# Soft mixture of experts beside differential attention on eight cores: first transfers through one queue, another order of two products, and another split of one subtraction

## The chip, the cores and the metric

The kernel runs on 8 cores of one Trainium2 chip, the same program on each, with the tokens shared out: each core owns 512 of the 4096 tokens. Nothing is exchanged between cores. The time is the device time in microseconds (us) of the slowest core. A core has five engines, each with its own in-order stream of instructions, which wait for each other through semaphores: TensorE (PE in the profile), VectorE (DVE), ScalarE (ACT), GpSimd (POOL) and SyncE (SP, which only issues transfers here).

## The reference

Cut to what matters. x has 16 x 256 tokens of 128 features.

```python
xn = layernorm(x)
x + attention(xn) + soft_moe(xn)

def attention(x):                       # 16 heads of 64, two score maps each
    q1, q2, k1, k2, v1, v2 = projections of x with Wq, Wk, Wv
    a1 = softmax(causal(q1 @ k1.T / 8)); a2 = softmax(causal(q2 @ k2.T / 8))
    lam = exp(lq1 . lk1) - exp(lq2 . lk2) + 0.8
    return ((a1 @ v1 - lam * (a2 @ v2)) * 0.2) @ Wo

def soft_moe(x):                        # 64 experts of 32 slots
    logits = (x @ phi_w.T + phi_b).reshape(t, z, 64, 32)
    D = softmax(logits, axis=3)         # over the slots of an expert: dispatch
    C = softmax(logits, axis=2)         # over the experts: combine
    X = clip(D.T @ x)                   # summed over ALL tokens
    X = tanh(normalised(X))
    Y = X @ expert_w + expert_b
    return C @ Y
```

The sum over all tokens in X is why every core computes the logits and the dispatch softmax of all 4096 tokens, and the rest (attention, combine) for its own 512 alone.

## The kernel before

Every engine's program is written out by hand around one counter, the step n. The 2048 slots are cut in four quarters of 512 and the tokens in 32 tiles of 128, which gives 128 steps; a step is one tile by one quarter. The first 16 steps (N0) are the core's own four tiles in all quarters; their logits are kept (comb) for the combine softmax. For each step the work is:

- TensorE: logits, three matmuls of 512 columns (the helper product3, lines 164 to 166: high and low parts of both operands) into one of two banks of ps_l (up to step EARLY = 18 a third bank helps);
- VectorE: the maximum over each expert's 32 slots (gmax, or gneg, L1060 and L1063);
- the subtraction of that maximum, in one of three ways. Through TensorE (via_pe): a matmul adds the negated maximum to the bank (shift, L524), and ScalarE takes the exponential straight from the bank. Through GpSimd (via_pool): ScalarE first copies the logits to disp (L825), GpSimd subtracts there (L355). Otherwise VectorE subtracts from the bank into disp (L1070);
- ScalarE: the exponential (L841); VectorE: the sum (dsum, L1077) and, for two steps together, its inverse (L1087);
- GpSimd: the multiplication with the inverse (normalise, L404), and TensorE: the dispatch product into ps_x (L540; two recorded instructions each). It comes LAG = 5 steps after its logits.

disp has R = 8 buffers. A bank may take the next logits when its last reader is done: the exponential with via_pe, the copy with via_pool, VectorE's subtraction otherwise.

Beside the steps runs attention, in 16 windows of eight steps (WIN): window w, place i holds for example the transposes of the probabilities (i = 0, L585), the scores (i = 1, L556), the product with v (i = 3, L599), projections for the next unit (odd windows, i = 4 to 6). GpSimd normalises half of the scores (i = 5, L410) and makes the low part of the next weights, of v at i = 7 of an odd window, of the projections at i = 7 of an even one. VectorE's maxima and sums for the combine softmax (L1151, L1161) lie in windows 3 to 12.

In TensorE's loop a step is: attention's part, other small work, dispatch(n - 5), logits(n + 1), shift(n). At the very start TensorE runs warm-up matmuls on the mask (warm_up, L700), then transposes the first tokens (L497), then projects (L164). Ahead of these ScalarE makes the high part of the weights (L787) and GpSimd first subtracts phi's last row (L362, which waits for both parts of phi's first quarter) and then makes the low part of the weights (L337). The first transfers are x's own tiles, the weights and lqk on SP's queue, and the two parts of phi's first quarter on ScalarE's queue. phi_end (a row of 512 per quarter) and lqk are each one row in memory that a transfer writes to all 128 partitions.

Of the kernel before, what the change touches and what calls it, by code (L numbers as in the profile page):

```python
# [19 lines left out]
P = 128  # L20
NCORES = 8
NB, S, D = 16, 256, 128
# [70 lines left out]


def via_pool(n):
    return n % 2 == 1 and N0 <= n < E_STEP and (n - 1) % (2 * WIN) != 2 * WIN - 2


def via_pe(n):
    return n % 4 == 0 and n < 80 or n < N0  # L100


def by_dve(n):
# [65 lines left out]
def build(nc, x, x_own_t, w, lqk, phi_tb, phi_end, expert_w, expert_b, out):  # L169
    with ExitStack() as ctx:  # L170
# [95 lines left out]
        def quarter(j):  # L266
            return slice(j * BK, (j + 1) * BK)
# [19 lines left out]
        @block.sync  # L287
        def _(sp):
            def load_weights(u):

                wait(sp, wo_lo, u - 1)
                wait(sp, v_lo, u - 1)
                sp.dma_start(raw(u), w[u]).then_inc(w_in[u % 2], 16)

            def load_experts(c):
                sp.dma_start(ew[c % 2][:], expert_w[c]).then_inc(ew_in[c % 2], 16)

            sp.dma_start(xn[:, 0:OWN, :], x[:, 0:OWN, :]).then_inc(x_in0, 16)
            sp.dma_start(w_raw[:, 0, 0:W_QK], w[0, :, 0:W_QK]).then_inc(w_in[0], 16)
            sp.dma_start(lq, lqk.partition_broadcast(P)).then_inc(lqk_in, 16)  # L300
            for j in range(1, NQ):
                sp.dma_start(phi_raw[:, quarter(j)], phi_tb[:, quarter(j)]).then_inc(phi_in[j], 16)
                sp.dma_start(phi_last[:, quarter(j)], phi_end[quarter(j)].partition_broadcast(P)).then_inc(phi_in[j], 16)
                if j == 1:
                    sp.dma_start(w_raw[:, 0, W_QK:], w[0, :, W_QK:]).then_inc(w_rest_in, 16)
            sp.dma_start(xn[:, OWN:4 * OWN, :], x[:, OWN:4 * OWN, :]).then_inc(x_in1, 16)
            sp.dma_start(xn[:, 4 * OWN:, :], x[:, 4 * OWN:, :]).then_inc(x_in2, 16)

            sp.wait_ge(ones_set, 2)
            for part in xT:  # L310
                row = f32(part[D - 1:D, columns(0)]).unsqueeze(1).to_broadcast([1, NXG - 1, PT])
                sp.dma_start(f32(part[D - 1:D, PT:]).rearrange("p (g c) -> p g c", c=PT), row).then_inc(ones_in, 16)
            load_weights(1)
            per_tile = expert_b.rearrange("(t r) h -> r t h", r=QT)
            for r in range(QT):
                sp.dma_start(eb[NP_ * r:NP_ * (r + 1)], per_tile[r].partition_broadcast(NP_)).then_inc(eb_in, 16)

            sp.wait_ge(phi_lo, NQ)
            for c in range(2):
                load_experts(c)  # L320
            for u in range(2, NU):
                load_weights(u)
            sp.wait_ge(xq_mm, 1)
            sp.dma_start(xres, x_own_t).then_inc(xres_in, 16)
            for c in range(2, NQ):

                sp.wait_ge(y_mm, c - 1)
                load_experts(c)
            sp.wait_ge(res_done, 1)
            sp.dma_start(out, xres).then_inc(out_in, 16)  # L330
            sp.wait_ge(out_in, 16)
# [151 lines left out]
        def _(pe):  # L483
# [217 lines left out]
                              mask[:].unsqueeze(1).to_broadcast([P, 2, S]), start=True, stop=True)  # L701

            pe.wait_ge(s_const, 4)
            warm_up(36)
            transpose_tokens(0, 0)
            warm_up(5)
            for i, k in enumerate((1, 2)):
# [8 lines left out]
            for n in range(LAST_STEP):  # L716
                if n >= OFF:
                    attend(*window(n))
                for g in range(1, NXG):
                    if n == X_STEP[g]:  # L720
                        transpose_tokens(g, x_bank(g))
                for j in range(SLOTS_A):
                    if n == SLOT_STEP[j]:
                        transpose_slots(j, 2)
                    if n == HIDDEN_STEP[j]:
                        transpose_hidden(j, 2)
                    if n == EXPERT_STEP[j]:
                        experts(j, 1)
                mix(some(MIX_BESIDE.get(n, 0)))
                dispatch(n - LAG)  # L730
                if n == 0:
                    logits(1)
                    project(0, 3, 1)
                    logits(2)
                elif n <= EARLY - 2:
                    logits(n + 2)
                elif EARLY <= n < STEPS - 1:
                    logits(n + 1)
                shift(n)

            def last_slots(side, k):
# [40 lines left out]
        def _(act):  # L782
# [172 lines left out]
                act.wait_ge(phi_sub, j + 1)  # L955
                nc.scalar.activation(phiT[0][:, quarter(j)], phi_raw[:, quarter(j)], ACT.Copy).then_inc(phi_hi, 1)

            act.dma_start(phi_raw[:, quarter(0)], phi_tb[:, quarter(0)]).then_inc(phi_in[0], 16)
            act.dma_start(phi_last[:, quarter(0)], phi_end[quarter(0)].partition_broadcast(P)).then_inc(phi_in[0], 16)
            act.wait_ge(warm, 1)  # L960
            nc.scalar.activation(spare[:], spare[:], ACT.Sqrt)
            act.wait_ge(ln, 1)
# [316 lines left out]
def declare(nc):  # L1279

    def given(name, *shape):
        return nc.dram_tensor(name, shape, F32, kind="ExternalInput").ap()

    out = nc.dram_tensor("out_t", (D, PT), F32, kind="ExternalOutput").ap()
    build(nc, given("x", P, NTT, D), given("x_own_t", D, PT), given("w", NU, P, W_QK + W_V + W_O), given("lqk", 4, DH),
          given("phi_tb", D, NS_), given("phi_end", NS_), given("expert_w", NQ, D, EB * D), given("expert_b", NE, D), out)


# [33 lines left out]
```

## Time and profile before

| | |
|---|---|
| median of 3 runs | 395.9 us (394.56 to 397.79) |
| the profiled execution | 396.64 us |
| its span on the slowest core (6) | 394.8 us |
| spans of the eight cores | 392.2 to 394.8 us |
| busy on core 6 | TensorE 375.1, VectorE 320.3, GpSimd 293.4, ScalarE 280.5 us |
| moved on core 6 | 14.20 MB |

The median is of whole runs; the rows further down are of the one profiled execution, and the span is what its first and last instruction enclose. Busy times of an engine overlap with others', and a matmul's end is modelled, so of TensorE the starts say more than the shares.

### The profile page before, as it was taken

The numbers are of one execution on the slowest core, as the hardware profiler recorded it, in microseconds if no ns is written. First come the engines' busy times: TensorE is split into PE (matmuls) and PEld (weight loads), VectorE is DVE, ScalarE is ACT, GpSimd is POOL, SyncE is SP. The second block draws the span as 40 slices with busy tenths as digits, with TensorE's granted clock in tenths as the row PEclk, the third lists the DMA queues.
The fourth block names the chain that finished last, engine by engine and source line by source line (L and its number), as shares of the span: only waits on it lengthen the run. The fifth ranks groups of instructions, "written<-read, shape, count | busy, mean of one in ns | idle before, by whom it ended". The sixth has DMA issues, their size and how long they took to land.

```text
span 394.8 us, 6647 instructions; the slowest of 8 cores (392.2 to 394.8 us)
## 1 busy us (share of the span) xinstructions
PE 375.1 (95%) x1921; PEld 242.0 (61%) x1921; DVE 320.3 (81%) x846; ACT 280.5 (71%) x740; POOL 293.4 (74%) x299
## 2 busy tenths in 40 slices
PE   7778899989999999999999999999999999999996
PEld 3455566556666766676667666666657666576543
DVE  0569677957897999979997899989887998778951
ACT  1678769597867976597868885896949498636621
POOL 2338957899988969898899879997988676524420
PEclk9898999999999999999999999999999999999999
DMA  7990600000100010001000010002000000600000
GB/s 118 292 221 13 259 2 1 1 2 0 48 0 2 1 46 2 0 1 49 1 2 1 9 40 0 2 2 73 1 2 1 2 1 2 213 2 0 2 0 27
DMA packets 6062, 14.20 MB, mean 36 GB/s; under 512 B 510, under 2 KB 2814, under 8 KB 5388
## 3 DMA queue, kind: packets, MB, share of 16 engines
q1 hardware_dynamic: 5740, 13.27, 11.7%
q10 hardware_dynamic: 288, 0.52, 0.7%
q8 instruction: 16, 0.26, 0.3%
q14 instruction: 18, 0.15, 0.1%
HBM read 13.50 MB, written 0.26 MB: 35 GB/s over the span
## 4 chain that ended last, share of the span: by engine, by line
PE 41%; DVE 24%; ACT 12%; POOL 12%; issue 8%; DMA 2%; DVEq 0%; ACTq 0%
PE ps_x L540 12%; POOL disp L404 5%; DVE dsum L1077 4%; DVE e L1128 3%; PE ps_l L164 3%; DVE gmax L1063 3%; PE ps_out L669 3%; PE ps_l L166 3%; PE ps_l L165 3%; PE ps_a L556 3%; DVE disp L1070 2%; PE ps_o L599 2%; ACT e L875 2%; DMA xn<-x 2%; DVE cstat_by_quarter L1161 2%
## 5 line engine op out<-in xcount | busy, mean ns | idle before, releaser
L404 POOL TENSOR_TENSOR disp<-disp,dinv 128x512 f32<-128x512 f32 x127 | 132.0, 1063 | 38.4 <-DVE dinv L1087 38.2
L540 PE MATMUL ps_x<-disp,xn 128*128 128x512 f32 x256 | 135.2, 611 | 4.7 <-POOL disp L404 4.2
L164 PE MATMUL ps_l<-phiT,xT 128*128 128x512 f32 x122 | 92.3, 757 | 3.4 <-ACT disp L841 3.4
L1077 DVE TENSOR_REDUCE dsum<-disp 128x16 f32<-128x512 f32 x128 | 86.6, 678 | 7.8 <-ACT disp L841 7.6
L841 ACT ACTIVATE disp<-disp 128x512 f32<-128x512 f32 x96 | 60.5, 631 | 17.2 <-POOL disp L355 14.7
L875 ACT ACTIVATE e<-e,neg_max 128x256 f32<-128x256 f32 (+1 forms) x128 | 56.6, 448 | 14.2 <-DVE neg_max L1128 14.0
L355 POOL TENSOR_TENSOR disp<-disp,gmax 128x512 f32<-128x512 f32 x40 | 42.1, 1054 | 21.9 <-DVE gmax L1063 21.6
L540 PEld LDWEIGHTS ps_x<-disp,xn 128*128 128x128 f32 x256 | 41.6, 189 | 19.1 <-POOL disp L404 8.2
L166 PE MATMUL ps_l<-phiT,xT 128*128 128x512 f32 x122 | 48.5, 397 | 0.0
L165 PE MATMUL ps_l<-phiT,xT 128*128 128x512 f32 x122 | 48.4, 396 | 0.0
L1063 DVE TENSOR_REDUCE gmax<-ps_l 128x16 f32<-128x512 f32 x56 | 37.6, 672 | 12.6 <-PE ps_l L166 12.0
L164 PEld LDWEIGHTS ps_l<-phiT,xT 128*128 128x128 f32 x122 | 23.2, 190 | 37.2 <-issue 36.2
L825 ACT ACTIVATE disp<-ps_l 128x512 f32<-128x512 f32 x39 | 23.3, 598 | 28.4 <-PE ps_l L166 28.3
L416 POOL TENSOR_TENSOR comb<-comb,cstat 128x512 f32<-128x512 f32 x32 | 41.1, 1292 | 0.0
L1128 DVE CUSTOM_DVE_ANT_0 e<-ps_a,mask 128x256 f32<-128x256 f32 (+1 forms) x128 | 38.1, 344 | 1.4 <-PE ps_a L556 1.4
L165 PEld LDWEIGHTS ps_l<-phiT,xT 128*128 128x128 f32 x122 | 23.3, 191 | 25.6 <-issue 25.2
L1070 DVE TENSOR_TENSOR disp<-ps_l,gmax 128x512 f32<-128x512 f32 x56 | 38.1, 681 | 0.0
L1063 DVE TENSOR_REDUCE gmax<-disp 128x16 f32<-128x512 f32 x40 | 27.1, 679 | 2.8 <-ACT disp L825 2.6
L889 ACT ACTIVATE pT<-ps_a 128x512 f32<-128x512 f32 x48 | 25.4, 617 | 4.8 <-PE ps_a L585 4.8
L410 POOL TENSOR_TENSOR e<-e,inv 128x1024 f32<-128x1024 f32 x15 | 28.5, 1899 | 0.0
L556 PE MATMUL ps_a<-qk 64*128 64x128 f32 (+1 forms) x256 | 26.6, 338 | 0.4 <-ACT pT L889 0.3
L556 PEld LDWEIGHTS ps_a<-qk 64*128 64x128 f32 x256 | 22.1, 186 | 7.6 <-issue 5.2
(152 smaller groups left out, 708.7 us busy)
## 6 DMA issues: line engine op xcount, KB each, us to landing
w_raw<-w SPq DMA_DIRECT2D x7, 448.0 KB, 3.3
phi_raw<-expert_w SPq DMA_DIRECT2D x2, 1024.0 KB, 5.7
phi_last<-expert_w SPq DMA_DIRECT2D x2, 1024.0 KB, 6.5
xn<-x SPq DMA_DIRECT2D x1, 1024.0 KB, 15.9
eb<-expert_b SPq DMA_DIRECT2D x4, 256.0 KB, 12.6
phi_raw<-phi_tb SPq DMA_DIRECT2D x3, 256.0 KB, 7.6
phi_last<-phi_end SPq DMA_DIRECT2D x3, 256.0 KB, 8.7
xn<-x SPq DMA_DIRECT2D x1, 768.0 KB, 12.4
```

The source lines that it names most:

```text
L164: pe.matmul(out, w_hi, m_hi, start=start, stop=False, skip_group_check=True)
L165: pe.matmul(out, w_hi, m_lo, start=False, stop=False, skip_group_check=True)
L166: return pe.matmul(out, w_lo, m_hi, start=False, stop=stop, skip_group_check=True)
L404: nc.gpsimd.tensor_tensor(part, part, dinv[:, n % R, :].unsqueeze(2).to_broadcast([P, EB, NP_]), ALU.mult).then_inc(d_norm, 1)
L540: pe.matmul(ps_x[:, 0, :], xn[:, t, :], disp[:, n % R, :], start=opens(n), stop=closes(n)).then_inc(xt_mm, 1)
L556: return pe.matmul(to, queries, keys, start=(i, tile) in ((0, 1), (1, 0), (1, 1)), stop=True, skip_group_check=True)
L841: nc.scalar.activation(part, src, ACT.Exp).then_inc(d_exp, 1)
L875: ins = nc.scalar.activation(dst, dst, ACT.Exp, bias=neg_max[:, c:c + 1], scale=-1.0, accum_out=total[:, c:c + 1])
L1063: nc.vector.tensor_reduce(gmax[:, n % R, :], by_expert(src), AX.X, ALU.max).then_inc(g_done, 1)
L1070: nc.vector.tensor_tensor(by_expert(disp[:, n % R, :]), by_expert(logits_copy(n) if copied(n) else bank(n)), gmax[:, n % R, :].unsqueeze(2 ...
L1077: nc.vector.tensor_reduce(dsum[:, n % R, :], by_expert(disp[:, n % R, :]), AX.X, ALU.add).then_inc(d_sum, 1)
L1128: nc.vector.tensor_tensor_reduce(out=dst, in0=part, in1=here, scale=-1.0, scalar=HIGHEST, op0=ALU.add, op1=ALU.min, accum_out=neg_max[:, c ...
```

## The change

Six edits:

- The two transfers of phi's first quarter go from ScalarE's queue to SP's, behind x and ahead of the weights.
- warm_up ahead of the first transposes has 28 matmuls, not 36.
- via_pool takes every odd step from 16 to 106; before, 31, 47, 63, 79 and 95 were left to VectorE.
- via_pe, beyond the first 16 steps, takes 48, 52, 56, 60, 64 and 68; before, all multiples of four from 16 to 76. The other ten go to VectorE.
- From step 18 on TensorE issues logits(n + 1) before dispatch(n - 5), not after it.
- lqk and phi_end are given in memory once for each of the 128 partitions, so that their transfers read 128 different rows.

```diff
--- before.py
+++ after.py
@@ -93,11 +93,11 @@
 
 
 def via_pool(n):
-    return n % 2 == 1 and N0 <= n < E_STEP and (n - 1) % (2 * WIN) != 2 * WIN - 2
+    return n % 2 == 1 and N0 <= n < E_STEP
 
 
 def via_pe(n):
-    return n % 4 == 0 and n < 80 or n < N0
+    return n % 4 == 0 and 48 <= n < 72 or n < N0
 
 
 def by_dve(n):
@@ -296,11 +296,13 @@
                 sp.dma_start(ew[c % 2][:], expert_w[c]).then_inc(ew_in[c % 2], 16)
 
             sp.dma_start(xn[:, 0:OWN, :], x[:, 0:OWN, :]).then_inc(x_in0, 16)
+            sp.dma_start(phi_raw[:, quarter(0)], phi_tb[:, quarter(0)]).then_inc(phi_in[0], 16)
+            sp.dma_start(phi_last[:, quarter(0)], phi_end[:, quarter(0)]).then_inc(phi_in[0], 16)
             sp.dma_start(w_raw[:, 0, 0:W_QK], w[0, :, 0:W_QK]).then_inc(w_in[0], 16)
-            sp.dma_start(lq, lqk.partition_broadcast(P)).then_inc(lqk_in, 16)
+            sp.dma_start(lq, lqk).then_inc(lqk_in, 16)
             for j in range(1, NQ):
                 sp.dma_start(phi_raw[:, quarter(j)], phi_tb[:, quarter(j)]).then_inc(phi_in[j], 16)
-                sp.dma_start(phi_last[:, quarter(j)], phi_end[quarter(j)].partition_broadcast(P)).then_inc(phi_in[j], 16)
+                sp.dma_start(phi_last[:, quarter(j)], phi_end[:, quarter(j)]).then_inc(phi_in[j], 16)
                 if j == 1:
                     sp.dma_start(w_raw[:, 0, W_QK:], w[0, :, W_QK:]).then_inc(w_rest_in, 16)
             sp.dma_start(xn[:, OWN:4 * OWN, :], x[:, OWN:4 * OWN, :]).then_inc(x_in1, 16)
@@ -701,7 +703,7 @@
                               mask[:].unsqueeze(1).to_broadcast([P, 2, S]), start=True, stop=True)
 
             pe.wait_ge(s_const, 4)
-            warm_up(36)
+            warm_up(28)
             transpose_tokens(0, 0)
             warm_up(5)
             for i, k in enumerate((1, 2)):
@@ -727,7 +729,8 @@
                     if n == EXPERT_STEP[j]:
                         experts(j, 1)
                 mix(some(MIX_BESIDE.get(n, 0)))
-                dispatch(n - LAG)
+                if n < EARLY:
+                    dispatch(n - LAG)
                 if n == 0:
                     logits(1)
                     project(0, 3, 1)
@@ -736,6 +739,8 @@
                     logits(n + 2)
                 elif EARLY <= n < STEPS - 1:
                     logits(n + 1)
+                if n >= EARLY:
+                    dispatch(n - LAG)
                 shift(n)
 
             def last_slots(side, k):
@@ -955,8 +960,6 @@
                 act.wait_ge(phi_sub, j + 1)
                 nc.scalar.activation(phiT[0][:, quarter(j)], phi_raw[:, quarter(j)], ACT.Copy).then_inc(phi_hi, 1)
 
-            act.dma_start(phi_raw[:, quarter(0)], phi_tb[:, quarter(0)]).then_inc(phi_in[0], 16)
-            act.dma_start(phi_last[:, quarter(0)], phi_end[quarter(0)].partition_broadcast(P)).then_inc(phi_in[0], 16)
             act.wait_ge(warm, 1)
             nc.scalar.activation(spare[:], spare[:], ACT.Sqrt)
             act.wait_ge(ln, 1)
@@ -1282,8 +1285,8 @@
         return nc.dram_tensor(name, shape, F32, kind="ExternalInput").ap()
 
     out = nc.dram_tensor("out_t", (D, PT), F32, kind="ExternalOutput").ap()
-    build(nc, given("x", P, NTT, D), given("x_own_t", D, PT), given("w", NU, P, W_QK + W_V + W_O), given("lqk", 4, DH),
-          given("phi_tb", D, NS_), given("phi_end", NS_), given("expert_w", NQ, D, EB * D), given("expert_b", NE, D), out)
+    build(nc, given("x", P, NTT, D), given("x_own_t", D, PT), given("w", NU, P, W_QK + W_V + W_O), given("lqk", P, 4, DH),
+          given("phi_tb", D, NS_), given("phi_end", P, NS_), given("expert_w", NQ, D, EB * D), given("expert_b", NE, D), out)
 
 
 def kernel(L0_attn_x, L0_attn_Wq, L0_attn_Wk, L0_attn_Wv, L0_attn_Wo, L0_attn_lq1, L0_attn_lk1, L0_attn_lq2,
@@ -1303,9 +1306,9 @@
     x = a(L0_attn_x).reshape(NTT, P, D)
     shared = {
         "w": np.ascontiguousarray(w),
-        "lqk": np.stack([a(L0_attn_lq1), a(L0_attn_lk1), a(L0_attn_lq2), a(L0_attn_lk2)]),
+        "lqk": np.tile(np.stack([a(L0_attn_lq1), a(L0_attn_lk1), a(L0_attn_lq2), a(L0_attn_lk2)]), (P, 1, 1)),
         "phi_tb": np.concatenate([a(L0_ffn_phi_w).T[:D - 1], a(L0_ffn_phi_b)[None]]),
-        "phi_end": np.ascontiguousarray(a(L0_ffn_phi_w)[:, D - 1]),
+        "phi_end": np.tile(a(L0_ffn_phi_w)[:, D - 1], (P, 1)),
         "expert_w": np.ascontiguousarray(a(L0_ffn_expert_w).reshape(NQ, EB, D, D).transpose(0, 2, 1, 3).reshape(NQ, D, EB * D)),
         "expert_b": np.ascontiguousarray(a(L0_ffn_expert_b)),
     }
```

What stands in a row at the start, on SP's queue, before:

```order
1 L298 DMA xn<-x 128x512
2 L299 DMA w_raw<-w 128x512
3 L300 DMA xslot<-lqk 128x256
4 L302 DMA phi_raw<-phi_tb 128x512
5 L303 DMA phi_last<-phi_end 128x512
6 L305 DMA w_raw<-w 128x384
```

and now (w_raw is the weights' buffer, phi_raw and phi_last the two parts of a quarter of phi):

```order
1 L298 DMA xn<-x 128x512
2 L299 DMA phi_raw<-phi_tb 128x512
3 L300 DMA phi_last<-phi_end 128x512
4 L301 DMA w_raw<-w 128x512
5 L302 DMA xslot<-lqk 128x256
6 L304 DMA phi_raw<-phi_tb 128x512
```

Two transfers came in between x and the weights; the weights went from second to fourth place.

TensorE in steps 52 and 53, before. The row with gneg is the shift of step 52, the three rows ahead of it are the logits of step 53, the last three those of step 54:

```order
379 L540 MATMUL ps_x<-disp,xn 128x512
380 L164 MATMUL ps_l<-phiT,xT 128x512
381 L165 MATMUL ps_l<-phiT,xT 128x512
382 L166 MATMUL ps_l<-phiT,xT 128x512
383 L524 MATMUL ps_l<-gneg,ident_r 128x512
384 L636 MATMUL ps_a<-ident_r,comb 128x128 x4
385 L540 MATMUL ps_x<-disp,xn 128x512
386 L164 MATMUL ps_l<-phiT,xT 128x512
387 L165 MATMUL ps_l<-phiT,xT 128x512
388 L166 MATMUL ps_l<-phiT,xT 128x512
```

and now:

```order
371 L164 MATMUL ps_l<-phiT,xT 128x512
372 L165 MATMUL ps_l<-phiT,xT 128x512
373 L166 MATMUL ps_l<-phiT,xT 128x512
374 L542 MATMUL ps_x<-disp,xn 128x512
375 L526 MATMUL ps_l<-gneg,ident_r 128x512
376 L638 MATMUL ps_a<-ident_r,comb 128x128 x4
377 L164 MATMUL ps_l<-phiT,xT 128x512
378 L165 MATMUL ps_l<-phiT,xT 128x512
379 L166 MATMUL ps_l<-phiT,xT 128x512
380 L542 MATMUL ps_x<-disp,xn 128x512
```

Each dispatch product moved behind the logits, so between the shift and the next logits into its bank there is one dispatch product less.

VectorE around step 32, before (gneg is the negated maximum for the shift, dsum the sum of step 30):

```order
232 L1087 RECIPROCAL dinv<-dsum 128x32
233 L1060 TENSOR_REDUCE gneg<-ps_l 128x16
234 L1077 TENSOR_REDUCE dsum<-disp 128x16
235 L1161 TENSOR_REDUCE cstat_by_quarter<-comb 128x32
236 L1077 TENSOR_REDUCE dsum<-disp 128x16
```

and now:

```order
238 L1090 RECIPROCAL dinv<-dsum 128x32
239 L1066 TENSOR_REDUCE gmax<-ps_l 128x16
240 L1080 TENSOR_REDUCE dsum<-disp 128x16
241 L1073 TENSOR_TENSOR disp<-ps_l,gmax 128x512
242 L1164 TENSOR_REDUCE cstat_by_quarter<-comb 128x32
243 L1080 TENSOR_REDUCE dsum<-disp 128x16
```

One subtraction over 512 columns came in; the same happens at the nine other steps.

## Rows read from the trace of the kernel before

**Rows 1.** The page, busy time by engine and shares of the ending chain.
```profile
PE 375.1 (95%) x1921; PEld 242.0 (61%) x1921; DVE 320.3 (81%) x846; ACT 280.5 (71%) x740; POOL 293.4 (74%) x299
...
PE 41%; DVE 24%; ACT 12%; POOL 12%; issue 8%; DMA 2%; DVEq 0%; ACTq 0%
```

**Rows 2.** Timeline of core 6 around step 52: start, duration, engine, line, operation, tiles.
```profile
166.86 0.38 PE L524 MATMUL ps_l<-gneg,ident_r 128*128 128x512 f32 x1
...
167.07 0.60 PE L636 MATMUL ps_a<-ident_r,comb 128*128 128x128 f32 x4
...
167.51 1.02 PE L540 MATMUL ps_x<-disp,xn 128*128 128x512 f32 x2
167.55 0.59 ACT L841 ACTIVATE disp<-ps_l 128x512 f32<-128x512 f32 x1
...
168.60 0.39 PE L165 MATMUL ps_l<-phiT,xT 128*128 128x512 f32 x1
...
168.83 0.40 PE L166 MATMUL ps_l<-phiT,xT 128*128 128x512 f32 x1
```

**Rows 3.** Stretches: length, then busy of PE, PEld, DVE, ACT, POOL, clock, DMA.
```profile
114.00:134.70 20.70, 20.21 (x106) 13.45 (x105) 17.86 (x46) 16.12 (x45) 19.02 (x18) 1.00 0.01 2
134.70:156.50 21.80, 21.42 (x104) 13.93 (x103) 21.62 (x51) 17.41 (x46) 18.63 (x19) 1.00 0.07 21
...
199.60:220.50 20.90, 20.90 (x115) 14.28 (x114) 17.42 (x44) 16.58 (x46) 20.90 (x20) 1.00 0.00 1
```

**Rows 4.** Timeline of core 6: x's statistics, first projection, maximum of step 12.
```profile
9.38 0.87 DVE L1017 BATCH_NORM_STATS2 stats<-xn 128x6 f32<-128x128 f32 x4 [8.53 <-DMA xn<-x]
...
15.91 0.79 PE L164 MATMUL ps_a<-xs,a_w 128*128 128x512 f32 x1
...
54.22 0.67 DVE L1060 TENSOR_REDUCE gneg<-comb 128x16 fp32r<-128x512 f32 x1
```

**Rows 5.** Timeline of core 7, the same places, warm-up, weights' low part and transposes.
```profile
2.02 9.24 PE L700 MATMUL ps_out<-mask 128*128 128x512 bf16 x36 [2.02 <-POOL mask L441]
...
5.07 0.87 DVE L1017 BATCH_NORM_STATS2 stats<-xn 128x6 f32<-128x128 f32 x4 [4.22 <-DMA xn<-x]
...
10.60 1.27 POOL L337 TENSOR_TENSOR a_w<-w_raw,a_w 128x512 fp32r<-128x512 f32 x1
...
11.11 0.60 PE L497 MATMUL ps_a<-ident_r,xn 128*128 128x128 f32 x4
...
13.12 0.50 PE L164 MATMUL ps_a<-xs,a_w 128*128 128x512 f32 x1 [0.33 <-DVE xs L1046]
...
51.89 0.67 DVE L1060 TENSOR_REDUCE gneg<-comb 128x16 fp32r<-128x512 f32 x1
```

**Rows 6.** Spans of three cores.
```profile
core 5: 393.5 us, clock 0.996
core 6: 394.8 us, clock 0.990
core 7: 392.5 us, clock 0.996
```

**Rows 7.** Transfers of core 6, then 7: KB, us from issue (1.17) to landing.
```profile
phi_last<-phi_end ACTq DMA_DIRECT2D x1, 256.0 KB, 10.9
w_raw<-w SPq DMA_DIRECT2D x1, 256.0 KB, 10.6
...
phi_last<-phi_end ACTq DMA_DIRECT2D x1, 256.0 KB, 8.0
```

**Rows 8.** Groups on the page: busy, mean ns of one, idle before, releaser.
```profile
L540 PE MATMUL ps_x<-disp,xn 128*128 128x512 f32 x256 | 135.2, 611 | 4.7 <-POOL disp L404 4.2
...
L355 POOL TENSOR_TENSOR disp<-disp,gmax 128x512 f32<-128x512 f32 x40 | 42.1, 1054 | 21.9 <-DVE gmax L1063 21.6
...
L1070 DVE TENSOR_TENSOR disp<-ps_l,gmax 128x512 f32<-128x512 f32 x56 | 38.1, 681 | 0.0
```

**Rows 9.** Timeline of core 6, TensorE, step 21.
```profile
81.16 1.13 PE L540 MATMUL ps_x<-disp,xn 128*128 128x512 f32 x2 [1.55 <-POOL disp L404]
```

## The prediction

> **What bounds the kernel now.** I read the page first for the shares, then the spans of the cores, the first 16 us of two cores, the stretches of eight steps, and last single rows. The page gives 394.8 us of span on the slowest core and 95% busy for TensorE, 81% for VectorE, 74% for GpSimd; the chain that ended last is spread, 41% TensorE, 24% VectorE, 12% GpSimd [rows 1]. A busy share of TensorE says little because the ends of matmuls are modelled, so I go by starts. From the dispatch product at 167.51 to the second of the three logits matmuls at 168.60 are 1.09 us, and the third follows 0.23 later [rows 2]: the dispatch product costs 1.09 - 0.23 = 0.86 us, a logits product 3 x 0.23 = 0.69, together 1.55 us a step, and between them nothing is idle. In the steady part TensorE is the bound, nearly back to back.
>
> It is not alone. By stretches of eight steps [rows 3]: from 134.7 to 156.5 us VectorE is busy 21.62 of 21.8 us; from 199.6 to 220.5 GpSimd is busy 20.90 of 20.9; from 114.0 to 134.7 VectorE has 20.7 - 17.86 = 2.8 us free. So work taken from TensorE gives time back only where VectorE and GpSimd have room, and work put on them costs only where they have none.
>
> The start is different. The metric is the slowest core, and the eight don't start alike. On core 6 the first x tile is there at 9.4 us and the first projection runs at 15.91 [rows 4]; on core 7 x is there at 5.1, but TensorE runs its warm-up from 2.02 for 9.24 us, and the transposes wait for its end: 11.11, first projection 13.12 [rows 5]. At step 12 core 6 is at 54.22 and core 7 at 51.89, and the spans end 394.8 against 392.5 [rows 4 to 6]: of a lead of 2.8 us at the first projection 2.3 are left at step 12 (0.82 of it), and those 2.3 reach the end whole. A microsecond at the start is thus worth 0.8 at the end of that core, but the slowest core gains only down to the next one: core 5 stands at 393.5 [rows 6].
>
> **The change, part by part.** The sum is made against the profiled execution: 396.64 us, that is 394.8 of span and 1.8 around it. The median shown, 395.9, is 0.7 below, and the difference is carried over to it.
>
> *First transfers and warm-up.* All first transfers now go through SP's queue: x, both parts of phi's first quarter, the weights, lqk; the broadcasts from one row become full reads of the same size. ScalarE no longer issues two. Before, all four that matter had landed on core 6 by 1.17 + 10.9 = 12.1 us, the weights at 11.8 [rows 7]. With the weights last of the four in one queue the late bound for them is that same 12.1: then the high part (0.6, an estimate from ScalarE's copy-like pass of the same size, 0.59, [rows 2]) and the low part (1.27, [rows 5]), so a first projection at 14.0, 1.9 before today's. The early bound is the warm-up: eight fewer at 0.21 us (the slot of a matmul as wide, [rows 2]) to 0.257 us (9.24 / 36, [rows 5]) end it 1.7 to 2.1 earlier, so core 7 goes to 11.1 to 11.4, and core 6, if x is there in time as on core 7, to 11.4 too, 4.5 earlier. On core 7 the transfers are down by 1.17 + 8.0 = 9.2 [rows 7] and 1.9 later is 11.1: warm-up and weights come out together, nothing more is late. At the end that gives core 6 394.8 - 0.82 x 1.9 = 393.2 to 394.8 - 0.82 x 4.5 = 391.1, core 7 392.5 - 1.7 = 390.8, core 5 393.5 - 1.7 = 391.8 (a shorter warm-up alone). The slowest is at 391.8 to 393.2: -1.6 to -3.0 us. I take -2.5, nearer to the gain, because x no longer shares the DMA engines with phi. The transfers behind (phi's later quarters, the rest of x) move the same bytes and are asked for a few microseconds earlier; that they are late then is a rival.
>
> Core 6's x took until 9.4 us for its 256 KB while two queues were served side by side [rows 4, 7]. The Trainium skill (DMA: Bandwidth & Descriptors, "Queues, rings and completion order") says the same of the mechanism: SP and ScalarE each own a ring on the same 16 engines, an engine takes turns between rings, and within a ring descriptors start in order. By that rule x gets earlier and the weights, now fourth, later: it is the condition of the rival on the weights, and the late bound above is what it would make.
>
> *Shifts that leave TensorE.* The rule for the maximum through TensorE shrinks from n % 4 == 0 up to 80 to 48 to 68: ten steps (16 to 44, 72, 76) lose the shift product and get a subtraction on VectorE. A shift takes a slot of 0.21 us, from its start at 166.86 to the next one at 167.07 [rows 2]. Ten are 2.1 us; those at 44 and 76 lie where VectorE has no room, so eight count: -1.7.
>
> *Subtractions.* VectorE gets ten of 0.68 us and loses five (31, 47, 63, 79, 95), which GpSimd now does at 1.05 us, with a copy on ScalarE each [rows 8]. In 134.7 to 156.5 it is one in, one out: even. In 114.0 to 134.7 it is two more, 1.4 us into 2.8 free [rows 3]. Before that four more, with one out. The bounds are 0 and 3 net subtractions where VectorE leads (2.0 us); I take +0.6, since the row with no room is even. GpSimd's five are 5.3 us spread over five stretches, none of them the full one of [rows 3]; taken at 0, and 1.05 each if the cover is gone. ScalarE's copies (it is 71% busy) at 0.
>
> *Logits ahead of the dispatch product.* From step 18 on, TensorE issues the logits of n+1 before the dispatch product of n-5. The sum of work is the same, and two dispatch products lie between successive uses of a bank as before. What changes is that TensorE has 0.69 us of work to do while it waits for GpSimd's normalised tile: the wait at 81.16 (1.55 us, [rows 9]) shrinks by up to that. The group of the dispatch product shows 4.2 us of such waits [rows 8], and the longest four are at most 0.69 each here; the bounds are 0 and 4 x 0.69 = 2.8, and I take half, -1.4, since part of what is won is waited for on GpSimd again.
>
> It has a price. A bank with a shift is free only after its exponential. Around step 52 the shift starts at 166.86 and the exponential of that bank ends at 167.55 + 0.59 = 168.14, 1.28 us later; shift, transposes (0.21 and 4 x 0.11) and the dispatch product (0.86) fill 1.51 us before the next logits want the bank, so nothing is seen of it [rows 2]. Now the dispatch product stands ahead of the shift and only the transposes lie between: 1.28 - 0.65 = 0.6 us idle at step 54's logits, and the same 16 steps on, after the shift of 68. After 48, 56, 60 and 64 the next step opens with twelve transposes (12 x 0.11 = 1.3 us) or two projections (6 x 0.23 = 1.4), which cover it. So +1.2; the bounds are 0 (the exponential waits less for ScalarE) and 6 x 1.07 = 6.4 (1.28 - 0.21 each), if those covers too were gone.
>
> **Sum.** -2.5 - 1.7 + 0.6 - 1.4 + 1.2 = -3.8 us: 392.8 for an execution like the profiled one, and 392.1 against the median.
>
> **The rivals.** *Everything is gained:* -3.0 at the start, -2.1 for the shifts, -2.8 for the waits, no new idle time: -7.9, 388.0. For it: TensorE is back to back, so each slot saved moves all behind it. Against: VectorE at 21.62 of 21.8 [rows 3] takes the lead in every second stretch.
>
> *Nothing at the start:* if x is late on some core whatever the queue, or the weights wait behind phi until the old time, the slowest core keeps its 15.9 and the rest gives -1.3: 394.6. For it: 9.4 us for a first tile has no cause in the rows that is the queue's alone; on core 7 the same program had it at 5.1.
>
> *VectorE becomes the bound in steps 16 to 47 (slower):* seven subtractions net there; if none is covered, 7 x 0.68 = 4.8, with the two idle stretches 1.2, no shift gain, no waits gained and -1.6 at the start: +4.4, 400.3. It decides from the point at which more than the 2.8 us free in 114.0 to 134.7 is asked for; two subtractions ask 1.4, so a delay of 1.4 more from the stretch before would do it.
>
> **Chances.** Forecast 0.45 (390.5 to 394.5), all gained 0.25 (387.5 to 390.5), nothing at the start 0.18 (394 to 396.5), VectorE 0.12 (396 to 401). 387.5 to 397 leaves out a little over 1 in 10; it takes in the bounds of the start (1.4 us) and of the waits. A measurement of this kernel tells about 1%, 4 us, from no change: faster by more takes the lower part of the forecast and the second case, 0.43; slower by more needs most of the last, 0.07; the rest 0.50.
>
> **What the profile after would show.** Right: first projection at 11 to 14 us on every core and the spans within 1.5 us of each other; logits ahead of dispatch with no idle time at the product of the dispatch but some 0.6 us ahead of the logits at steps 54 and 70; VectorE still with idle time in steps 25 to 40. Wrong: x or the weights landing after 10 us; VectorE over 99% busy in two stretches in a row before step 48; ScalarE waiting for GpSimd's subtraction at the five new steps.

## The result and the profile after

The changed kernel took 395.24 us in the median (393.14 the fastest) where the kernel before took 396.67 on the same chip: a ratio of 0.9953, with an interval of 0.9939 to 0.9967. It is faster by 0.47%, and the forecast was 1.0%: right in sign, about twice too large. The medians, here and below, are of all runs, but ratios and every other comparison leave out the runs in which one half of the chip was disturbed.

The page's busy times and shares of the ending chain, after:

```profile
PE 370.6 (94%) x1903; PEld 238.6 (61%) x1903; DVE 322.3 (82%) x851; ACT 283.8 (72%) x745; POOL 298.2 (76%) x304
...
PE 49%; DVE 17%; POOL 13%; ACT 11%; issue 8%; DVEq 0%; ACTq 0%; POOLq 0%
```

Against [rows 1] TensorE has 4.5 us less to do, and every other engine more: VectorE 2.0, ScalarE 3.3, GpSimd 4.8. Of its instructions 18 are gone, ten shifts and eight of the warm-up. The work moved as planned. The span of the slowest core fell only from 394.8 to 393.2 us. Spans of four cores after, which answer to [rows 6]:

```profile
core 0: 393.2 us, clock 0.996
core 1: 390.6 us, clock 0.996
...
core 3: 393.2 us, clock 0.996
...
core 7: 391.4 us, clock 0.996
```

There are two groups: cores 0, 3 and 5 at 393.2, the five others at 390.6 to 391.4. The start tells them apart. Timeline of TensorE and VectorE on core 1:

```profile
2.02 7.74 PE L702 MATMUL ps_out<-mask 128*128 128x512 bf16 x28 [2.02 <-POOL mask L443]
...
3.59 0.87 DVE L1020 BATCH_NORM_STATS2 stats<-xn 128x6 f32<-128x128 f32 x4 [2.73 <-DMA xn<-x]
...
9.60 0.60 PE L499 MATMUL ps_a<-ident_r,xn 128*128 128x128 f32 x4
...
11.61 0.50 PE L164 MATMUL ps_a<-xs,a_w 128*128 128x512 f32 x1 [0.33 <-DVE xs L1049]
...
49.07 0.67 DVE L1063 TENSOR_REDUCE gneg<-comb 128x16 fp32r<-128x512 f32 x1
```

The same places on core 3:

```profile
2.02 9.02 PE L702 MATMUL ps_out<-mask 128*128 128x512 bf16 x28 [2.02 <-POOL mask L443]
...
3.74 0.87 DVE L1020 BATCH_NORM_STATS2 stats<-xn 128x6 f32<-128x128 f32 x4 [2.88 <-DMA xn<-x]
...
10.88 0.60 PE L499 MATMUL ps_a<-ident_r,xn 128*128 128x128 f32 x4
...
12.89 0.50 PE L164 MATMUL ps_a<-xs,a_w 128*128 128x512 f32 x1 [0.33 <-DVE xs L1049]
...
51.68 0.67 DVE L1063 TENSOR_REDUCE gneg<-comb 128x16 fp32r<-128x512 f32 x1
```

x is there before 3.8 us on both, where core 6 had it at 9.38 [rows 4] and core 7 at 5.07 [rows 5]; the first projection runs at 11.61 and 12.89, where it ran at 15.91 and 13.12. The lateness of x is gone. The 1.28 us between the two cores at the first projection are those of the warm-up (7.74 against 9.02 us for the same 28 matmuls). But at step 12 they are 2.61 us apart. Something more happens in between, and the stretches show it. Core 3, then core 1, from 38 us on (columns as in [rows 3], the clock is the third last):

```profile
38.00:41.80 3.80, 1.94 (x15) 1.56 (x14) 2.16 (x7) 3.76 (x9) 3.31 (x9) 1.00 0.99 254
41.80:45.20 3.40, 3.40 (x9) 1.78 (x9) 1.27 (x2) 0.34 (x1) 3.40 (x5) 0.51 0.94 357
```

```profile
25.60:29.00 3.40, 3.38 (x7) 2.10 (x7) 3.40 (x17) 2.64 (x11) 3.15 (x4) 0.50 0.41 75
38.00:41.80 3.80, 2.25 (x12) 1.49 (x11) 2.58 (x7) 3.00 (x7) 3.46 (x8) 1.00 0.93 351
41.80:45.20 3.40, 3.40 (x23) 2.32 (x23) 2.04 (x8) 1.09 (x2) 3.40 (x5) 1.00 0.03 13
```

Each core has one stretch of 3.4 us at half the clock (0.5, 1.2 GHz) after the warm-up. On core 1 it lies at 25.6 to 29.0, on core 3 at 41.8 to 45.2, where TensorE gets 9 records done instead of 23. From the maximum of step 10 to that of step 11 it is 5.57 us on core 3 and 3.74 on core 1: 1.8 us, which no later step gives back. Cores 0 and 5 have the late one too, the five others the early one. In nineteen runs the slowest core was at 393.0 to 393.6 in eighteen, and at 391.4 in the one run that was timed at 393.14. The other runs have no trace, only spans, but these fall into the same two groups, so the slowest core of this kernel is as a rule one with the late stretch, whatever else is gained.

From step 12 on the cores of the kernel before agree with each other within 0.3 us, and so do those of the changed kernel, so the steady part can be read more finely than the time of the whole. I took the start of VectorE's maximum in each step, and the time between chosen steps (a number worked out from two rows of the same line; the length for before is core 6's, for after core 3's):

| steps | before | after |
|---|---|---|
| 12 to 17 | 16.31 | 16.73 |
| 17 to 25 | 20.92 | 22.26 |
| 25 to 33 | 22.59 | 21.48 |
| 33 to 41 | 20.63 | 19.96 |
| 41 to 49 | 21.83 | 21.90 |
| 49 to 65 | 43.08 | 42.90 |
| 65 to 73 | 20.94 | 22.07 |
| 73 to 81 | 23.79 | 23.76 |
| 81 to 97 | 39.73 | 41.99 |
| 97 to 127 | 86.16 | 83.85 |
| 17 to 127 | 299.66 | 300.16 |

What was forecast as a gain of 1.3 us in the steady part is a loss of 0.9 (0.4 up to step 17, 0.5 after). It isn't that nothing happened: by the table 4.1 us are won in 25 to 41 and 97 to 127, and 4.7 are lost in 17 to 25, 65 to 73 and 81 to 97. But much of that is a swing at two of the cuts, since the new split changes what stands ahead of the maximum in VectorE's queue: from step 25 to 26 it is 0.85 us instead of 2.34, and from 97 to 98 0.85 instead of 2.60. With these two cuts one step later, 17 to 26 and 26 to 41 are 0.15 and 0.3 us shorter than before, 81 to 98 is 0.5 longer and 98 to 127 0.6 shorter. The 1.1 us lost in 65 to 73 stand. In the stretches of core 3 that answer to [rows 3] (steps 33 to 41, 41 to 49 and 65 to 73), and for most of 81 to 89:

```profile
112.10:132.10 20.00, 19.15 (x101) 12.72 (x100) 18.88 (x47) 16.14 (x45) 18.66 (x18) 1.00 0.00 1
132.10:154.00 21.90, 20.58 (x97) 12.96 (x96) 21.71 (x50) 16.73 (x45) 18.53 (x18) 1.00 0.08 21
196.90:219.00 22.10, 21.76 (x120) 15.07 (x119) 18.03 (x46) 17.57 (x47) 22.10 (x21) 1.00 0.00 1
241.50:261.90 20.40, 19.95 (x104) 13.20 (x105) 18.95 (x46) 16.04 (x43) 20.40 (x20) 1.00 0.00 1
```

VectorE's full stretch (41 to 49) is as full and as long as it was: 21.71 of 21.9 against 21.62 of 21.8 [rows 3]. The stretch that was full on GpSimd, 20.90 of 20.9, is full again but 22.1 long, with 21 records instead of 20: 1.1 to 1.2 us longer, about what one more subtraction of 1.05 us would make it. And there is a second one, 81 to 89, with GpSimd busy 20.40 of 20.4.

Groups of the page after that answer to [rows 8], with the two that took over the waits:

```profile
L542 PE MATMUL ps_x<-disp,xn 128*128 128x512 f32 x256 | 131.4, 597 | 3.9 <-POOL disp L406 3.4
L1080 DVE TENSOR_REDUCE dsum<-disp 128x16 f32<-128x512 f32 x128 | 86.9, 680 | 16.8 <-ACT disp L846 16.5
L846 ACT ACTIVATE disp<-disp 128x512 f32<-128x512 f32 x106 | 66.6, 629 | 24.5 <-POOL disp L357 23.1
...
L164 PE MATMUL ps_l<-phiT,xT 128*128 128x512 f32 x122 | 63.4, 520 | 6.4 <-ACT disp L846 4.0
L357 POOL TENSOR_TENSOR disp<-disp,gmax 128x512 f32<-128x512 f32 x45 | 47.2, 1049 | 21.2 <-DVE gmax L1066 21.2
```

The dispatch product's waits went from 4.7 to 3.9 us, far less than half of them; the logits' waits rose from 3.4 (before, not shown above) to 6.4; ScalarE's exponential now waits 23.1 us for GpSimd's subtraction (14.7 before), and VectorE's sum 16.5 us for the exponential (7.6 before).

### The profile page after: what moved, and what is told of

The parts are those of the page before. It is cut to its first block, busy times and chain, and to the rows that moved or that the text cites. A ratio compares the mean times of both kernels' runs of the same rounds, so it can differ in the third digit from the quotient of the medians.

```text
span 393.2 us, 6631 instructions; the slowest of 8 cores (390.6 to 393.2 us)
## 1 busy us (share of the span) xinstructions
PE 370.6 (94%) x1903; PEld 238.6 (61%) x1903; DVE 322.3 (82%) x851; ACT 283.8 (72%) x745; POOL 298.2 (76%) x304
## 4 chain that ended last, share of the span: by engine, by line
PE 49%; DVE 17%; POOL 13%; ACT 11%; issue 8%; DVEq 0%; ACTq 0%; POOLq 0%
PE ps_x L542 14%; POOL disp L406 5%; PE ps_l L164 5%; PE ps_out L671 4%; PE ps_l L166 3%; PE ps_l L165 3%; PE ps_a L558 3%; DVE e L1131 3%; POOL comb L418 3%; DVE gmax L1066 3%; DVE dsum L1080 3%; PE ps_o L601 3%; POOL disp L357 2%; PE ps_out L702 2%; ACT disp L846 2%
## 5 line engine op out<-in xcount | busy, mean ns | idle before, releaser
L542 PE MATMUL ps_x<-disp,xn 128*128 128x512 f32 x256 | 131.4, 597 | 3.9 <-POOL disp L406 3.4
L1080 DVE TENSOR_REDUCE dsum<-disp 128x16 f32<-128x512 f32 x128 | 86.9, 680 | 16.8 <-ACT disp L846 16.5
L846 ACT ACTIVATE disp<-disp 128x512 f32<-128x512 f32 x106 | 66.6, 629 | 24.5 <-POOL disp L357 23.1
L164 PE MATMUL ps_l<-phiT,xT 128*128 128x512 f32 x122 | 63.4, 520 | 6.4 <-ACT disp L846 4.0
L357 POOL TENSOR_TENSOR disp<-disp,gmax 128x512 f32<-128x512 f32 x45 | 47.2, 1049 | 21.2 <-DVE gmax L1066 21.2
L542 PEld LDWEIGHTS ps_x<-disp,xn 128*128 128x128 f32 x256 | 47.2, 189 | 18.2 <-POOL disp L406 5.8
L166 PE MATMUL ps_l<-phiT,xT 128*128 128x512 f32 x122 | 48.2, 395 | 0.0
L165 PE MATMUL ps_l<-phiT,xT 128*128 128x512 f32 x122 | 48.2, 395 | 0.0
L1066 DVE TENSOR_REDUCE gmax<-ps_l 128x16 f32<-128x512 f32 x61 | 40.6, 665 | 6.3 <-PE ps_l L166 6.1
L1073 DVE TENSOR_TENSOR disp<-ps_l,gmax 128x512 f32<-128x512 f32 x61 | 41.6, 682 | 0.0
L164 PEld LDWEIGHTS ps_l<-phiT,xT 128*128 128x128 f32 x122 | 22.9, 188 | 25.3 <-issue 22.4
L830 ACT ACTIVATE disp<-ps_l 128x512 f32<-128x512 f32 x44 | 25.9, 588 | 7.9 <-PE ps_l L166 7.5
L1066 DVE TENSOR_REDUCE gmax<-disp 128x16 f32<-128x512 f32 x45 | 30.5, 678 | 0.5 <-ACT disp L830 0.5
L558 PE MATMUL ps_a<-qk 64*128 64x128 f32 (+1 forms) x256 | 25.7, 339 | 0.9 <-ACT pT L894 0.9
```

Source lines behind the costliest of these rows:

```text
L164: pe.matmul(out, w_hi, m_hi, start=start, stop=False, skip_group_check=True)
L165: pe.matmul(out, w_hi, m_lo, start=False, stop=False, skip_group_check=True)
L166: return pe.matmul(out, w_lo, m_hi, start=False, stop=stop, skip_group_check=True)
L357: nc.gpsimd.tensor_tensor(by_expert(dst), by_expert(src), gmax[:, n % R, :].unsqueeze(2).to_broadcast([P, EB, NP_]), ALU.subtract).then_in ...
L542: pe.matmul(ps_x[:, 0, :], xn[:, t, :], disp[:, n % R, :], start=opens(n), stop=closes(n)).then_inc(xt_mm, 1)
L558: return pe.matmul(to, queries, keys, start=(i, tile) in ((0, 1), (1, 0), (1, 1)), stop=True, skip_group_check=True)
```

## The experiments

Four kernels cut the change in its three parts: the start, the swap of the two products, and the split of the subtraction. They ran on one chip beside the kernel before, whose median there was 397.42 us. Two numbers are given for each beside the ratio: the median span over all cores of its runs, which is less at the mercy of one core than the slowest (before: 393.1 us), and the length of steps 17 to 127.

**The start alone.** The transfers, full reads and the shorter warm-up:

```diff
             sp.dma_start(xn[:, 0:OWN, :], x[:, 0:OWN, :]).then_inc(x_in0, 16)
+            sp.dma_start(phi_raw[:, quarter(0)], phi_tb[:, quarter(0)]).then_inc(phi_in[0], 16)
+            sp.dma_start(phi_last[:, quarter(0)], phi_end[:, quarter(0)]).then_inc(phi_in[0], 16)
...
-            warm_up(36)
+            warm_up(28)
...
-            act.dma_start(phi_raw[:, quarter(0)], phi_tb[:, quarter(0)]).then_inc(phi_in[0], 16)
-            act.dma_start(phi_last[:, quarter(0)], phi_end[quarter(0)].partition_broadcast(P)).then_inc(phi_in[0], 16)
```

> The kernel before with the first transfers and the shorter warm-up alone (SP's queue for all, full reads, 28 warm-up matmuls); order of the products and split of the subtraction as before. The changed kernel reaches step 17 at 68.4 us against 70.5 and then needs 300.2 us to step 127 against 299.7. Theory 1 (all that was gained is the start, the rest gained nothing): 299.7 +- 0.3 us from step 17 to 127 and a span of 393.2 - 0.9 = 392.2 to 392.5, so faster than the changed kernel by 0.6 to 0.9 us. Theory 2 (the start would be lost again without the other parts, as VectorE or GpSimd are the bound until step 40): steps 17 to 127 take 301 us or more and the span is 394 or more.

Measured: 394.11 us, ratio 0.9898 (0.9873 to 0.9924). The median over the cores is 390.3, 2.8 us under the kernel before. Steps 17 to 127 take 299.76, as before. The slowest core was at 390.7 and 390.8 in two of four runs and at 392.3 in the two others; those two carry the late half clock. Core 2 is the slowest of the profiled run, its stretch:

```profile
41.70:45.10 3.40, 3.40 (x8) 1.62 (x8) 1.28 (x2) 0.19 (x2) 3.40 (x4) 0.50 0.84 325
```

What follows: all that the change gains, and more, is in its start. By the slowest core that is about 4.0 us (the interval of the ratio says 3.0 to 5.0), but four runs in two groups tell no more than that, and the better estimate is the 2.8 us over all cores. How much of it is the queue and how much the warm-up wasn't tried apart.

**The swap alone.** The old start and the old split:

```diff
-                dispatch(n - LAG)
+                if n < EARLY:
+                    dispatch(n - LAG)
...
                     logits(n + 1)
+                if n >= EARLY:
+                    dispatch(n - LAG)
                 shift(n)
```

> The kernel before with the other order alone: logits ahead of the dispatch product from step 18 on. Theory 1 (the order is what brings new idle time: transposes of tokens, banks with a shift): steps 17 to 127 take 301.5 to 304 us, against 299.7 before, and it is slower by 0.5 to 1%; with sixteen steps through TensorE it has at least four waits of 0.5 us or more at the logits after a shift. Theory 2 (the order gains 0.69 us at waits for GpSimd and costs nothing): 297 to 299 us, faster by 0.2 to 0.7%.

Measured: 397.97 us, ratio 1.0009 (0.9992 to 1.0026); median over the cores 393.9, 0.8 more than before. The mean over the same cores is only 0.3 more, and the slowest core of the profiled run reaches step 17 at 72.5 us against 70.5 before, though nothing ahead of step 18 was edited; so the steady part is the firmer reading. Steps 17 to 127 take 299.94 to 301.42 us on seven cores, but 298.63 on core 7. The difference is in steps 17 to 25: 22.72 to 24.22 against 21.66, where the kernel before has 20.92. It has two waits of 0.5 us or more at the logits after a shift, not the four expected, and seven cores lie between the ranges of the two theories. On every core TensorE's logits at step 21 now wait for the bank of step 20's shift. Core 4, then core 7:

```profile
84.67 0.76 PE L164 MATMUL ps_l<-phiT,xT 128*128 128x512 f32 x1 [3.03 <-ACT disp L844]
```

```profile
79.85 0.47 PE L164 MATMUL ps_l<-phiT,xT 128*128 128x512 f32 x1 [3.03 <-ACT disp L844]
```

The stretches around it, core 4, then core 7:

```profile
78.00:83.00 5.00, 3.64 (x23) 2.04 (x22) 2.60 (x11) 1.54 (x6) 4.50 (x9) 1.00 0.00 0
83.00:88.00 5.00, 3.33 (x9) 2.19 (x10) 2.97 (x7) 5.00 (x18) 5.00 (x7) 0.66 0.00 0
```

```profile
73.00:78.00 5.00, 3.82 (x23) 2.04 (x22) 2.77 (x13) 1.36 (x4) 4.50 (x9) 1.00 0.00 0
78.00:83.00 5.00, 3.15 (x18) 2.57 (x19) 2.78 (x6) 5.00 (x19) 5.00 (x7) 1.00 0.02 3
```

The wait is the same 3.03 us on both. On core 4 the clock is at half from 84.3 us on, when the wait is nearly over (0.66 is the mean of a stretch of 5 us), and the first matmul of the logits takes 0.76 instead of 0.47 us. Seven cores of eight have such a stretch between 80.5 and 87.9 us, and pay 1.1 to 2.6 us more in steps 17 to 25. Core 7, with the same wait, kept the full clock. The Trainium skill (TensorE: Matmul & The Clock Gate, "HAM oscillation — how this bites in real kernels") says that idle time between bursts of matmuls puts the array back to its half clock; this trace agrees on seven cores and not on core 7.

The 0.74 us that core 7 pays in steps 17 to 25 are not the price of that wait: with the new split, which has no shift at step 20, the swap costs 0.70 us in the same steps (21.56 to 22.26). There ScalarE copies the sum of steps 12 to 15 out of ps_x, for which it waits for the dispatch product of step 15, and the swap has put this product behind three matmuls of the logits. Start and split, core 3, then the changed kernel, core 3:

```profile
76.57 0.60 ACT L849 ACTIVATE slots<-ps_x 128x512 f32<-128x512 f32 x1 [3.10 <-PE ps_x L542]
```

```profile
77.33 0.60 ACT L852 ACTIVATE slots<-ps_x 128x512 f32<-128x512 f32 x1 [3.79 <-PE ps_x L542]
```

The copy starts 8.23 us after VectorE's maximum of step 17 (68.34) without the swap and 8.92 us after it (68.41) with it. ScalarE's exponentials stand behind it, and the maximum of step 21 is late by the same 0.69 us. Not all of that is kept: from step 17 to 26 core 7 of the swap alone takes 23.42 us, 0.16 more than before. With the old split these are 8.22 us (before, core 6) and 8.93 us (the swap alone, core 7).

Where no clock is lost, the swap is worth 299.66 - 298.63 = 1.0 us: +0.74 in 17 to 25 and +0.50 in 65 to 73, against -0.3 in 33 to 41, -0.35 in 57 to 65 and -1.6 in 97 to 121.

**The split alone.** The old start and order:

```diff
 def via_pool(n):
-    return n % 2 == 1 and N0 <= n < E_STEP and (n - 1) % (2 * WIN) != 2 * WIN - 2
+    return n % 2 == 1 and N0 <= n < E_STEP
...
 def via_pe(n):
-    return n % 4 == 0 and n < 80 or n < N0
+    return n % 4 == 0 and 48 <= n < 72 or n < N0
```

> The kernel before with the other split alone: ten steps from TensorE to VectorE, five from VectorE to GpSimd. Theory 1 (VectorE is the bound in steps 16 to 47, so its seven subtractions more cost there): steps 17 to 49 take 2 us longer than the 86.0 us of before and the token transposes wait for VectorE's maxima; 17 to 127 is 301 to 303. Theory 2 (TensorE's ten slots of 0.21 us come back): 297.5 to 299.5 us.

Measured: 400.62 us, ratio 1.0091 (1.0066 to 1.0116); median over the cores 396.5, 3.4 more than before. It is the part that loses: 0.4 us in steps 12 to 17 and 3.1 in 17 to 127 (302.79). That is the number of theory 1 but not its reason, since steps 17 to 49 take no longer than before.

**The start and the split.** The two edits together, without the swap:

> The changed kernel without the other order of products, that is start and split alone. If the order is what costs, it takes 297.5 to 299.5 us from step 17 to 127 and is faster than the changed kernel by 1 us or more; if the order is what still gains and the split costs, 301 to 303 us and slower than the changed kernel by 1 us or more. If both are worth nothing, within 0.5 us of its 300.2.

Measured: 397.92 us, ratio 1.0013 (0.9997 to 1.0028); median over the cores 393.7, which is 3.4 more than the start alone. Steps 17 to 127 take 302.83. These two parts add up: the split costs the same 3.4 us with either start, and the start gains the same 2.8. The swap on top of these two gives the changed kernel, whose 300.16 are 2.7 less than 302.83: with the new split the swap is worth 2.7 us, with the old one 1.0 or, with the clock lost, less than nothing.

Where the split loses, by stretches (each worked out as in the table above; core 2 of the start, core 3 of the start and split):

| steps | start | start and split | |
|---|---|---|---|
| 17 to 49 | 85.99 | 85.91 | seven of the ten shifts gone, GpSimd new at 31 and 47 |
| 49 to 65 | 43.05 | 43.07 | GpSimd new at 63 |
| 65 to 73 | 20.97 | 22.45 | shift of 72 gone |
| 73 to 81 | 23.79 | 23.65 | shift of 76 gone, GpSimd new at 79 |
| 81 to 89 | 19.94 | 20.82 | nothing edited |
| 89 to 97 | 19.80 | 21.46 | GpSimd new at 95 |
| 97 to 127 | 86.20 | 85.48 | nothing edited |

The shifts that left TensorE in 17 to 49 gained nothing to speak of. The loss begins at 65. The stretch 81 to 97 loses 2.5 us although the only edits near it are GpSimd's subtractions of steps 79 and 95; step 95 shows how. Timeline of the start alone, core 2 (VectorE subtracts for step 95 at 278.31; the maxima of steps 96 and 97 are at 279.17 and 281.49):

```profile
278.31 0.68 DVE L1070 TENSOR_TENSOR disp<-ps_l,gmax 128x512 f32<-128x512 f32 x1
...
279.00 1.89 POOL L412 TENSOR_TENSOR e<-e,inv 128x1024 f32<-128x1024 f32 x1
...
279.17 0.63 DVE L1063 TENSOR_REDUCE gmax<-ps_l 128x16 f32<-128x512 f32 x1
...
279.83 0.63 ACT L843 ACTIVATE disp<-disp 128x512 f32<-128x512 f32 x1
...
280.90 0.68 DVE L1077 TENSOR_REDUCE dsum<-disp 128x16 f32<-128x512 f32 x1
281.49 0.68 DVE L1063 TENSOR_REDUCE gmax<-disp 128x16 f32<-128x512 f32 x1
```

Start and split, core 3 (GpSimd subtracts for step 95 at 283.34, behind its normalisation of the scores; the same maxima are at 281.67 and 285.69):

```profile
281.49 1.90 POOL L412 TENSOR_TENSOR e<-e,inv 128x1024 f32<-128x1024 f32 x1
281.67 0.63 DVE L1063 TENSOR_REDUCE gmax<-ps_l 128x16 f32<-128x512 f32 x1
...
283.34 1.05 POOL L357 TENSOR_TENSOR disp<-disp,gmax 128x512 f32<-128x512 f32 x1
284.42 0.63 ACT L843 ACTIVATE disp<-disp 128x512 f32<-128x512 f32 x1 [1.49 <-POOL disp L357]
285.09 0.69 DVE L1077 TENSOR_REDUCE dsum<-disp 128x16 f32<-128x512 f32 x1 [1.61 <-ACT disp L843]
285.69 0.67 DVE L1063 TENSOR_REDUCE gmax<-disp 128x16 f32<-128x512 f32 x1
```

VectorE's subtraction didn't wait for the scores; GpSimd's stands in its queue behind 1.90 us of them. ScalarE idles 1.49 us, VectorE 1.61, and the maximum of step 97, which stands behind the sum of step 95 on VectorE, comes 4.02 us after that of step 96 instead of 2.32: those 1.7 us are the loss of 89 to 97. Part of it is a swing again: by step 103 0.7 us are given back, which is the row of 97 to 127, and from step 94 to 103 it is 25.34 us against 24.35, so that 1.0 us is the price of step 95. In 81 to 89 GpSimd itself is full, 20.80 of 20.8 us, where it had 0.6 us to spare in the start alone:

```profile
243.40:264.20 20.80, 20.11 (x109) 13.55 (x108) 18.45 (x46) 16.01 (x44) 20.80 (x20) 1.00 0.01 1
```

```profile
241.70:261.70 20.00, 19.52 (x107) 13.15 (x104) 18.52 (x47) 15.85 (x43) 19.41 (x18) 1.00 0.01 1
```

That the 1.0 us at step 95 is lost by GpSimd's place in its own queue is shown. That the 1.5 us of 65 to 73 come from the subtraction of step 63 is argued from GpSimd's full stretch there, and so are the 0.9 us of 81 to 89; the halves of the split weren't run one by one.

## Why the forecast was right or wrong

**The start, -2.5: the mechanism right, the size near.** Measured -2.8 over the cores; by the slowest core, for which the forecast was made, some -4.0, with an interval of -3.0 to -5.0, beyond the stated -1.6 to -3.0. The transfer of x takes 2.8 to 3.5 us on every core of the changed kernel, where it took 4.0 to 9.1 before, and the first projection is at 11.6 to 12.9 us on every core, in the range of 11 to 14 given. The rule of the Trainium skill (DMA: Bandwidth & Descriptors, "Queues, rings and completion order") on turns between rings agrees in kind: the same 256 KB that took 8.6 us on core 6 and 4.3 on core 7 beside a second queue took 3.0 us on core 3 at the head of one; since the broadcasts became full reads in the same edit, the queue's own share isn't shown. The spans were not within 1.5 us of each other but 2.6: the half clock at 41.8 us, which the trace of before also had on cores 2, 4, 5 and 7 at 42 to 47 us, wasn't looked for.

**GpSimd's five subtractions, taken at 0: wrong, and the step that failed.** The forecast named their price if the cover is gone, 1.05 us each, so 5.3, and said that none of the five stretches was the full one of [rows 3]. But step 63 is two steps ahead of that full stretch, and at step 95 the subtraction stands behind the normalisation of the scores: there it cost 1.0 us by itself, the forecast's own price without cover, which is shown. At 31 and 47 no price shows, as 17 to 49 are even. How much of the rest of the loss is GpSimd's, in 65 to 73 (1.5 us) and 81 to 89 (0.9), is argued. The split as a whole cost 3.5 us where +0.6 and -1.7 were forecast for it, -1.1 in all. The sign that the forecast gave for this, ScalarE waiting for GpSimd's subtraction at the new steps, is what step 95 shows, and on the page the wait grew from 14.7 us to 22.4 with the split alone and 23.1 with the whole change.

**Shifts that leave TensorE, -1.7: wrong.** In 17 to 49, seven of them with two of GpSimd's subtractions gave less than 0.1 us. TensorE is busy 4.5 us less than before, the warm-up's share included, but its slots aren't what these steps wait for: with the split alone VectorE's maximum is 0.64 us late at step 25, 0.64 early at step 26 and level with before at step 29. That VectorE would be the bound in steps 16 to 47 (the rival with 0.12) didn't come about either. Its seven subtractions net are six: eight come in at 16 to 44, two go out at 31 and 47.

**Logits ahead of the dispatch product, -1.4 + 1.2: right in kind, wrong in size, with one price left out.** With the new split it gave -2.7 in all. The wait at step 21, 1.55 us in [rows 9] and 1.77 with the start and the split, is 1.08 after:

```profile
79.07 1.12 PE L542 MATMUL ps_x<-disp,xn 128*128 128x512 f32 x2 [1.08 <-POOL disp L406]
```

Over the page the dispatch product's waits for GpSimd fell from 6.6 us (start and split) to 3.4, 3.2 less, which is over the upper bound of 2.8 and not half of it. The new idle time was met. The logits of step 54 and of step 70, after:

```profile
165.09 0.60 ACT L846 ACTIVATE disp<-ps_l 128x512 f32<-128x512 f32 x1 [0.48 <-PE ps_l L526]
...
165.84 0.47 PE L164 MATMUL ps_l<-phiT,xT 128*128 128x512 f32 x1 [0.34 <-ACT disp L846]
...
208.21 0.47 PE L164 MATMUL ps_l<-phiT,xT 128*128 128x512 f32 x1 [0.34 <-ACT disp L846]
```

From the end of the four transposes' slots before to the start there are some 0.5 us each (the row's 0.34 and the modelled rest), where 0.6 each was forecast. Left out was ScalarE's copy of ps_x, which the swap makes 0.69 us late. The forecast took the parts as independent, and they aren't: the swap alone has the 3.03 us wait for the bank of step 20's shift, with the half clock at its end on seven cores; the new split removes just that shift, and no core of the changed kernel has a half clock there. The 1.7 us by which it is worth more with the new split against core 7 lie in 25 to 41 (0.85) and 65 to 73 (0.9); why is open.

**In sum:** -2.8 (start), +3.5 (split), -2.7 (swap) give -2.0 us, against -1.9 that 0.9953 means and -3.8 forecast. The sign was right, but partly by luck: the split's two terms were together off by 4.6 us, and the swap's, off the other way, made up for 2.5 of it. By number 395.24 lies in the range of the rival with nothing gained at the start (394 to 396.5), whose mechanism didn't come about: the start is what gained most.

Of the kernels run, the one with the start alone is the fastest against its own before, 0.9898 against 0.9953. From the stretches one step more is likely: the swap from step 97 on alone, without the new split, would add some -1.6 us, an estimate from the swap's own stretches there. It wasn't run.

## What to carry to other kernels

An operation moved to an engine with room on average must be placed in that engine's queue: what matters is what stands ahead of it there, and whether the stretch after it is full, not the engine's busy share. Parts of a change need not add up: from step 17 to 127 the swap lost 0.3 to 1.8 us on seven cores beside the old split and won 2.7 beside the new one, so cost an edit against the kernel with the others in it. When an engine issues two things in another order, ask who waits for the one that now comes later; here it was a copy on ScalarE. And read the clock of all cores by stretches before a forecast on the slowest core; here one stretch at half clock outweighs several edits.

## What the runs showed of the hardware

All cores run the same program, yet the stretch at half clock, 3.4 us long (6.8 on three cores), falls at 25 to 36 us on some and at 41 to 49 on others; at the second place it costs the changed kernel 1.8 us more in one step. In the profiled runs of all six kernels every core has at least one such stretch by step 12, but for two cores of the split alone, which have none; three cores have one at 15 to 19 us as well. One wait of 3.03 us in the steady part came with a half clock on seven of eight cores, which began between 0.7 us before the wait's end and 0.1 us after it, for 3.4 us on six of them and 6.8 on core 1, whose steps 17 to 25 are the longest (24.22 us). What decides which core gets which place isn't known from these runs.

The transfer of x, 256 KB, landed 4.0 to 9.1 us after its issue on the eight cores of the kernel before and after 2.8 to 3.5 us on those of the changed one. The same subtraction over 128x512 took 1.05 us on GpSimd and 0.68 on VectorE.
